# Down products of both mixture FFNs: one fp32 product in place of three split products

## The chip, the cores and the metric

The kernel runs on all eight cores of one Trainium2 chip. Each core works alone on two of the sixteen batches; there is no exchange between cores. The metric is the device time in microseconds of the slowest core. Before the change the median of 3 runs is 418.89 us (418.54 to 419.35).

## The reference

Six residual steps on x of 16 x 256 x 128, all in fp32:

```
x = x + 0.5 * L0_ffn(layernorm(x))
x = x +       L0_attn(layernorm(x))
x = x + 0.5 * L0_ffn(layernorm(x))
x = x + 0.5 * L1_ffn(layernorm(x))
x = x +       L1_attn(layernorm(x))
x = x + 0.5 * L1_ffn(layernorm(x))

L0_ffn: square(relu(x @ fc.T)) @ proj.T    8 experts, top 2, and a shared one, 512 wide
L1_ffn: silu(x @ W_up) @ W_down            64 experts, top 8, and a shared one, 64 wide
```

Each FFN is a shared expert plus the experts weighted by a router. The kernel computes all experts for all tokens and lets the router's weights be zero.

## The kernel before, in words

A core holds its two batches (256 tokens each) as two items. The phases F0, A0, F0, F1, A1, F1 run one after the other, each over both items. F0 and F1 are the FFNs, A0 and A1 the attentions.

An FFN item is cut into units: 18 in F0, 17 in F1. A unit holds two chunks of 128 hidden columns (unit 0 of F1 holds one), so an F0 item has 36 chunks and an F1 item 33. For each chunk TensorE makes an up product (128 hidden rows x 256 tokens) into a PSUM bank, and five units later (LAG) a down product that adds into one accumulator of 128 x 256.

The numbers are kept near fp32 by splitting: a value is a hi part (rounded to fp32r) plus a lo part (the rest). `three` (L1276) makes one product from three fp32r matmuls, hi x hi, hi x lo and lo x hi, which have lines L1280, L1281 and L1282. So a unit of two chunks is six matmuls up and six down.

Between up and down the other engines make h. In F0, ScalarE applies Relu (`act_of`, L741) and Square (`square_of`, L749) into h_f, GpSimd rounds it into hhi (`parts_of_unit`, L614), VectorE subtracts into hlo (`lo_of`, L1107). In F1, ScalarE applies Silu (L741), TensorE spreads the router's weight of the unit's two experts over a bank (`cb`, L1487), VectorE multiplies (`mult_of`, L1155), ScalarE rounds (`hi_of`, L757), and VectorE or GpSimd (L617, units of POOL_LO) subtracts. `down` waits for the lo part.

In F0 the router's weight is applied ahead: for each of four pairs of experts, GpSimd and ScalarE scale xn into xe (`gated_x`, L601 and L719), TensorE turns it (`turn_xe`, L1327), ScalarE rounds it into xehi (L731) and VectorE subtracts into xelo (L1100). The next four units wait for that xelo.

The weights come in pieces of 768 columns through four stage buffers: DMA on SyncE's queue, a hi part by GpSimd (L580) or ScalarE (L791), a lo part by VectorE (L939), and then the buffer is free for the next DMA. Up and down weights lie side by side, so 12 pieces carry F0's weights and 11 F1's. F1's first item waits until all of its pieces are split.

The next item's preparation (mean and variance, rstd on GpSimd, xn on VectorE at L964, turning, router, gates) lies in the current item at fixed units; every engine works through its instructions in the written order. Attention is fp32 throughout: the output products of A0 (`y_part`, L1582) are 16 for each item, 32 in all, each 128 x 128 from an unsplit fp32 `ot` and an unsplit fp32 `wout`.

Of the kernel before, what the change touches and what calls it, by code (L numbers as in the profile page):

```python
# [45 lines left out]
HR = 4  # L46
# [7 lines left out]
STAGES = 4  # L54

PHASES = ("F0", "A0", "F0", "F1", "A1", "F1")
LAST = len(PHASES) - 1
POOL_LO = (6, 7, 9, 10, 11, 13, 14, 15)


def takes(kind, c):


    if kind == "F1":
        return dict(act="act", h="dve", hi="act", lo="pool" if c in POOL_LO else "dve")
    return dict(act="act", h="act", hi="pool", lo="dve")
# [190 lines left out]
def build(nc, x_in, w0_in, router_in, wqkv_in, wout_in, w1_in, bias1_in, const_in, sel_in,  # L257
          wa1_in, bqk1_in, wo1_in, brow1_in, out):
    with ExitStack() as ctx:
# [144 lines left out]
        dma_stage = [sem(f"dma_stage{i}") for i in range(STAGES)]  # L404
        dma_out = sem("dma_out")
# [30 lines left out]
        hi_made = Made("hi", {"act": sem("hi_by_act"), "pool": sem("hi_by_pool")})  # L436
        lo_made = Made("lo", {"dve": sem("lo_by_dve"), "pool": sem("lo_by_pool")})
# [56 lines left out]
        def add_pieces(dram, hi, lo, cols, when):  # L494
            first = len(pieces)
            for n, c in enumerate(range(0, cols, PIECE)):
                size = min(PIECE, cols - c)
# [7 lines left out]

        P0 = add_pieces(w0_in, flat(w0hi), flat(w0lo), NC0 * 256, lambda n: (0, 0, -1 if n < STAGES else CPP * n // 2 - 5))
        PA0 = add_pieces(wqkv_in, wqkv_hi[:], wqkv_lo[:], 3 * HEADS * DH0, lambda n: (0, 1, 3 + 3 * n))
        P1 = add_pieces(w1_in, flat(w1hi), flat(w1lo), NC1 * 256, lambda n: (2, (3 + 3 * n) // NU0, (3 + 3 * n) % NU0))
        PA1 = add_pieces(wa1_in, wa1_hi[:], wa1_lo[:], 1024 + P, lambda n: (3, 0, 8 + 4 * n))
# [13 lines left out]
        def _(sp):  # L523
# [23 lines left out]
            for i in range(P0[1], len(pieces)):  # L547
                piece_in(i)
# [13 lines left out]
        def _(pool):  # L562
# [42 lines left out]
            def parts_of_unit(ph, it, c):  # L605

                g, n = slot(ph, it, c), width(ph, c)
                h, hi, lo = h_f[:, g % HR, 0:n], hhi[:, g % RING, 0:n], hlo[:, g % RING, 0:n]
                if TAKES[g]["hi"] == "pool":
                    pool.wait_ge(*h_made.at(g))  # L610

                    if down_done.past(ph, it, c + 1 - RING):
                        pool.wait_ge(down_done.sem, down_done.at(ph, it, c + 1 - RING))
                    nc.gpsimd.tensor_scalar(hi, h, 1.0, 1.0, ALU.mult, ALU.mult).then_inc(hi_made.by(g), 1)  # L614
                if TAKES[g]["lo"] == "pool":
                    pool.wait_ge(*hi_made.at(g))
                    nc.gpsimd.tensor_tensor(lo, h, hi.bitcast(F32), ALU.subtract).then_inc(lo_made.by(g), 1)  # L617

            def ffn_item(ph, it):
                nxt = following(ph, it)  # L620
                for c in range(UNITS[PHASES[ph]]):
# [16 lines left out]
                    parts_of_unit(ph, it, c)  # L638
# [44 lines left out]
        def _(act):  # L683
# [67 lines left out]
            def hi_of(ph, it, c):  # L751
                g, n = slot(ph, it, c), width(ph, c)
                act.wait_ge(*h_made.at(g))
# [3 lines left out]
                nc.scalar.activation(hhi[:, g % RING, 0:n], h_f[:, g % HR, 0:n], ACT.Copy).then_inc(hi_made.by(g), 1)  # L757
# [55 lines left out]
            def f1_item(ph, it):  # L813
                for c in range(NU1):
# [4 lines left out]
                    if c >= 1:  # L819
                        hi_of(ph, it, c - 1)  # L820
# [958 lines left out]
```

## Time and profile before

| what | value |
|---|---|
| median of 3 runs | 418.89 us |
| the profiled execution, its own time | 419.76 us |
| its span on the slowest core (core 1) | 418.0 us |
| spans of the eight cores | 413.4 to 418.0 us |
| mean granted TensorE clock, by core | 0.971 to 0.983 |
| busy: TensorE, VectorE, ScalarE, GpSimd | 364.0, 298.2, 294.8, 210.3 us |

The stages on core 1, by the starts of the first products: F0 runs until about 88 us, A0 until 147 us, the second F0 until 223 us, the first F1 until 297 us, A1 until 345 us, and the second F1 to the end. A matmul's busy time is the time from its start to its modelled end, and matmuls overlap, so what one costs in a stream is read from the distance between two starts.

### The profile page before, as it was taken

The page shows a single profiled execution, that of the slowest core. Times are in us where ns is not written, and L with a number is a line of the kernel's source. Part 1 is how long each engine was busy: PE and PEld are TensorE (multiplying, and loading weights), DVE is VectorE, ACT ScalarE, POOL GpSimd, SP SyncE. Part 2 cuts the span into 40 slices and gives each one's busy share as a digit, 9 for nine tenths or more (in the row PEclk, how much of TensorE's full clock was granted, in tenths as well). Part 3 has the DMA queues.
Part 4 walks back from the last instruction along what each step waited for, and adds up shares of the span by engine and source line. Part 5 has one row for each costly group of instructions (what it writes and reads, how often), then busy time and mean ns, then how long its engine had stood idle before and what let it go on. Part 6 is the DMA issues. An engine that isn't in the chain of part 4 may idle for free.

```text
span 418.0 us, 8626 instructions; the slowest of 8 cores (413.4 to 418.0 us)
## 1 busy us (share of the span) xinstructions
PE 364.0 (87%) x2868; PEld 320.9 (77%) x2868; DVE 298.2 (71%) x882; ACT 294.8 (71%) x708; POOL 210.3 (50%) x314
## 2 busy tenths in 40 slices
PE   2399889999999889887996998999799989798996
PEld 2298789986777569877996897989567657797995
DVE  4689879836566647986795878855768855868753
ACT  2588689767875549876894676666879965586772
POOL 2679578624444428875661255055558650134153
PEclk9999999999999999996998998999979999999999
DMA  7627402200000001212200100000000000000000
GB/s 170 182 78 196 127 0 77 78 0 2 2 2 2 2 1 41 66 49 75 72 26 0 28 2 0 2 0 2 2 2 2 0 2 2 0 2 0 14 2 13
DMA packets 7998, 13.80 MB, mean 33 GB/s; under 512 B 1329, under 2 KB 4274, under 8 KB 7954
## 3 DMA queue, kind: packets, MB, share of 16 engines
q1 hardware_dynamic: 7954, 13.26, 11.4%
q8 instruction: 23, 0.38, 0.4%
q14 instruction: 21, 0.17, 0.1%
HBM read 12.99 MB, written 0.26 MB: 32 GB/s over the span
## 4 chain that ended last, share of the span: by engine, by line
PE 50%; DVE 22%; issue 11%; POOL 9%; ACT 5%; DMA 2%; SPq 1%; DVEq 0%; POOLq 0%; ACTq 0%
PE bank L1280 11%; PE bank L1281 10%; PE bank L1282 10%; DVE hlo L1107 5%; PE bank L1616 4%; POOL hhi L614 4%; DVE h_f L1155 3%; PE bank L1639 3%; PE bank L1487 2%; PE bank L1605 2%; POOL xe L601 2%; PE bank L1582 2%; DMA stage<-in_w 2%; DVE xn L964 2%; PE bank L1607 2%
## 5 line engine op out<-in xcount | busy, mean ns | idle before, releaser
L741 ACT ACTIVATE r_f<-bank 128x512 f32<-128x512 f32 (+1 forms) x140 | 81.9, 585 | 19.9 <-PE bank L1282 18.8
L1107 DVE TENSOR_TENSOR hlo<-h_f,hhi 128x512 fp32r<-128x512 f32 (+1 forms) x108 | 84.5, 796 | 14.1 <-POOL hhi L614 12.1
L614 POOL TENSOR_SCALAR hhi<-h_f 128x512 fp32r<-128x512 f32 x72 | 60.6, 845 | 28.7 <-ACT h_f L749 27.6
L668 POOL TENSOR_SCALAR probs<-probs,rsums 128x128 f32<-128x128 f32 (+1 forms) x128 | 51.1, 412 | 44.0 <-DVE rsums L1198 43.8
L1155 DVE TENSOR_TENSOR h_f<-bank,r_f 128x512 f32<-128x512 f32 x64 | 43.9, 689 | 37.3 <-PE bank L1487 34.3
L617 POOL TENSOR_TENSOR hlo<-h_f,hhi 128x512 fp32r<-128x512 f32 x32 | 42.1, 1318 | 50.5 <-ACT hhi L757 50.5
L847 ACT ACTIVATE probs<-masked,negmax 128x128 f32<-128x128 f32 (+1 forms) x128 | 53.5, 421 | 19.1 <-DVE negmax L1184 18.6
L757 ACT ACTIVATE hhi<-h_f 128x512 fp32r<-128x512 f32 (+1 forms) x68 | 42.0, 618 | 34.8 <-DVE h_f L1155 33.9
L1184 DVE CUSTOM_DVE_ANT_0 masked<-bank,consts 128x128 f32<-128x128 f32 (+1 forms) x128 | 36.0, 319 | 34.8 <-PE bank L1607 34.3
L1280 PE MATMUL bank<-xehi,w0hi 128*128 128x256 f32 x128 | 39.4, 308 | 10.3 <-DVE xelo L1100 8.1
L749 ACT ACTIVATE h_f<-r_f 128x512 f32<-128x512 f32 x72 | 45.4, 632 | 2.3 <-DVE hlo L1107 0.6
L1280 PE MATMUL bank<-hhi,w0hi 128*128 128x256 f32 x144 | 42.9, 298 | 0.8 <-ACT acc_sb L695 0.8
L1280 PE MATMUL bank<-xthi,w1hi 128*128 128x256 f32 x132 | 39.6, 300 | 4.1 <-DVE w1lo L939 4.1
L1280 PE MATMUL bank<-hhi,w1hi 128*128 128x256 f32 x132 | 42.1, 319 | 0.8 <-ACT acc_sb L695 0.8
L1281 PE MATMUL bank<-hlo,w0hi 128*128 128x256 f32 x144 | 41.0, 285 | 0.0
L1282 PE MATMUL bank<-hhi,w0lo 128*128 128x256 f32 x144 | 41.0, 285 | 0.0
L1281 PE MATMUL bank<-xtlo,w1hi 128*128 128x256 f32 x132 | 38.2, 289 | 0.0
L1282 PE MATMUL bank<-xthi,w1lo 128*128 128x256 f32 x132 | 37.9, 287 | 0.0
L585 POOL TENSOR_TENSOR rstd<-var,nhalf 128x2 f32<-128x2 f32 x12 | 10.5, 877 | 53.2 <-DVE var L959 53.2
L1282 PE MATMUL bank<-xehi,w0lo 128*128 128x256 f32 x128 | 37.2, 291 | 0.0
L1281 PE MATMUL bank<-xelo,w0hi 128*128 128x256 f32 x128 | 37.2, 291 | 0.0
L1281 PE MATMUL bank<-hlo,w1hi 128*128 128x256 f32 x132 | 36.8, 279 | 0.0
(164 smaller groups left out, 1065.7 us busy)
## 6 DMA issues: line engine op xcount, KB each, us to landing
stage<-in_w SPq DMA_DIRECT2D x23, 384.0 KB, 3.3
stage<-in_wqkv SPq DMA_DIRECT2D x4, 384.0 KB, 4.3
wout<-in_wout SPq DMA_DIRECT2D x1, 512.0 KB, 6.4
sel<-in_sel SPq DMA_DIRECT2D x1, 384.0 KB, 7.6
stage<-in_wa SPq DMA_DIRECT2D x1, 384.0 KB, 3.1
x<-in_x SPq DMA_DIRECT2D x2, 128.0 KB, 5.1
wo<-in_wo SPq DMA_DIRECT2D x1, 256.0 KB
out<-x SPq DMA_DIRECT2D x2, 128.0 KB, 2.3
```

The costliest lines, as they stand in the source:

```text
L614: nc.gpsimd.tensor_scalar(hi, h, 1.0, 1.0, ALU.mult, ALU.mult).then_inc(hi_made.by(g), 1)
L617: nc.gpsimd.tensor_tensor(lo, h, hi.bitcast(F32), ALU.subtract).then_inc(lo_made.by(g), 1)
L668: ins = nc.gpsimd.tensor_scalar(p, p, rsums[:, u % PR, t:t + 1], 1.0, ALU.mult, ALU.mult)
L741: nc.scalar.activation(r_f[:, g % RR, 0:n], bank[g % UPB][:, 0:n], func).then_inc(act_made.by(g), 1)
L749: nc.scalar.activation(h_f[:, g % HR, :], r_f[:, g % RR, :], ACT.Square).then_inc(h_made.by(g), 1)
L757: nc.scalar.activation(hhi[:, g % RING, 0:n], h_f[:, g % HR, 0:n], ACT.Copy).then_inc(hi_made.by(g), 1)
L847: ins = nc.scalar.activation(dst, src, ACT.Exp, bias=negmax[:, u % PR, t:t + 1], scale=-1.0, accum_out=sums[:, u % PR, t:t + 1])
L1107: nc.vector.tensor_tensor(hlo[:, g % RING, 0:n], h_f[:, g % HR, 0:n], hhi[:, g % RING, 0:n].bitcast(F32), ALU.subtract).then_inc(lo_made.b ...
L1155: ins = nc.vector.tensor_tensor(h, bank[gate_bank(ph, it, c)][:], r, ALU.mult)
L1280: nc.tensor.matmul(o, whi, vhi, start=start, stop=False)
L1281: nc.tensor.matmul(o, whi, vlo, start=False, stop=False)
L1282: return nc.tensor.matmul(o, wlo, vhi, start=False, stop=stop)
```

## The change

Down products become single matmuls of fp32 operands: the unsplit h (`h0`) and the unsplit down weights (`w0d`, `w1d`). Up products stay as they are. The rounding and subtracting of h goes on all three engines, with hhi, hlo and h_f. Only the up weights are staged and split (7 pieces for F0, the first two of 256 and 512 columns, and 6 for F1). The down weights are brought by DMA straight to their place: six transfers of 768 columns for F0, one of 4224 columns for F1, which SyncE issues once the last product of A0 is done. ScalarE now splits only pieces 0 and 2; all others are GpSimd's. The ring of h keeps six slots; Square and the multiplication now wait for the down product that frees the slot.

```diff
-    return dict(act="act", h="act", hi="pool", lo="dve")
+    return dict(act="act", h="act")
...
+UP0 = (256, 512, 768, 768, 768, 768, 768)
+DOWN0 = 6
...
-        BY_ACT = [0, 2, 5, 8, 11] + [i for i in range(*P1) if (i - P1[0]) % 2 == 0]
+        BY_ACT = [0, 2]
...
+            def down_in(i):
+                sp.dma_start(w0d[:, DOWN0 * i:DOWN0 * i + DOWN0, :].rearrange("p c k -> p (c k)"),
+                             w0d_in[:, DOWN0 * D * i:DOWN0 * D * (i + 1)]).then_inc(dma_down[i], 16)
...
+            sp.wait_ge(y_done.sem, y_done.at(2, 0, 0))
+            sp.dma_start(flat(w1d), w1d_in).then_inc(dma_w1d, 16)
...
-                if g >= HR:
-                    act.wait_ge(*lo_made.at(g - HR))
-                nc.scalar.activation(h_f[:, g % HR, :], r_f[:, g % RR, :], ACT.Square).then_inc(h_made.by(g), 1)
+                if down_done.past(ph, it, c + 1 - RING):
+                    act.wait_ge(down_done.sem, down_done.at(ph, it, c + 1 - RING))
+                nc.scalar.activation(h0[:, g % RING, :], r_f[:, g % RR, :], ACT.Square).then_inc(h_made.by(g), 1)
...
-                pe.wait_ge(*lo_made.at(s))
+                wd = w0d if kind == "F0" else w1d
+                pe.wait_ge(*h_made.at(s))
+                if (ph, it) == (0, 0) and 2 * c % DOWN0 == 0:
+                    pe.wait_ge(dma_down[2 * c // DOWN0], 16)
...
-                    mm = three(acc_of(it), whi[:, ch, 128:256], wlo[:, ch, 128:256], hhi[:, s % RING, cols],
-                               hlo[:, s % RING, cols], start=(c == 0 and n == 0),
-                               stop=(c == UNITS[kind] - 1 and n == len(chunks) - 1))
+                    start, stop = c == 0 and n == 0, c == UNITS[kind] - 1 and n == len(chunks) - 1
+                    mm = nc.tensor.matmul(acc_of(it), wd[:, ch, :], h0[:, s % RING, cols], start=start, stop=stop)
```

On TensorE, the first down products of the program (bank 3, ahead of the up products of unit 6) before:

```order
44 L1280 MATMUL bank<-hhi,w0hi 128x256
45 L1281 MATMUL bank<-hlo,w0hi 128x256
46 L1282 MATMUL bank<-hhi,w0lo 128x256
47 L1280 MATMUL bank<-hhi,w0hi 128x256
48 L1281 MATMUL bank<-hlo,w0hi 128x256
49 L1282 MATMUL bank<-hhi,w0lo 128x256
50 L1280 MATMUL bank<-xehi,w0hi 128x256
```

And now, in the same place (`h_98` is h0):

```order
44 L1376 MATMUL bank<-h_98,w0d 128x256 x2
45 L1266 MATMUL bank<-xehi,w0hi 128x256
46 L1267 MATMUL bank<-xelo,w0hi 128x256
47 L1268 MATMUL bank<-xehi,w0lo 128x256
48 L1266 MATMUL bank<-xehi,w0hi 128x256
```

Six matmuls of a unit's down step became two; the up step behind them is the same.

On VectorE, at the start of the second item of the second F0 (from the last step of its gate to the second xelo) before:

```order
359 L1037 TENSOR_TENSOR gate<-g_m 128x16
360 L1107 TENSOR_TENSOR hlo<-h_f,hhi 128x512 x3
361 L939 TENSOR_TENSOR w1lo<-stage,w1hi 128x768
362 L1107 TENSOR_TENSOR hlo<-h_f,hhi 128x512 x2
363 L1100 TENSOR_TENSOR xelo<-bank,xehi 128x512
364 L1107 TENSOR_TENSOR hlo<-h_f,hhi 128x512
365 L939 TENSOR_TENSOR w1lo<-stage,w1hi 128x768
366 L1107 TENSOR_TENSOR hlo<-h_f,hhi 128x512 x2
367 L1100 TENSOR_TENSOR xelo<-bank,xehi 128x512
```

And now:

```order
321 L1034 TENSOR_TENSOR gate<-g_m 128x16
322 L936 TENSOR_TENSOR w1lo<-stage,w1hi 128x768
323 L1097 TENSOR_TENSOR xelo<-bank,xehi 128x512
324 L936 TENSOR_TENSOR w1lo<-stage,w1hi 128x768
325 L1097 TENSOR_TENSOR xelo<-bank,xehi 128x512
```

Between the gate and the first xelo stood six instructions, and now stands one.

## Rows read from the trace of the kernel before

**Rows 1.** The page, part 1: busy time and instructions of each engine.
```profile
PE 364.0 (87%) x2868; PEld 320.9 (77%) x2868; DVE 298.2 (71%) x882; ACT 294.8 (71%) x708; POOL 210.3 (50%) x314
```

**Rows 2.** Waits of PE in 20.6 to 87 us: waited for, us, times, longest.
```profile
PE bank L1280 <- DVE xelo L1100: 2.6, 2, 1.5
PE bank L1280 <- DVE w0lo L939: 1.3, 1, 1.3
...
PE bank L1327 <- POOL xe L601: 0.4, 1, 0.4
PE bank L1287 <- DVE xn L964: 0.3, 1, 0.3
```

**Rows 3.** Waits of PE in 158 to 420 us, then one of those in A1.
```profile
PE bank L1287 <- DVE xn L964: 5.1, 6, 1.4
PE bank L1280 <- DVE w1lo L939: 4.1, 1, 4.1
PE bank L1280 <- DVE xelo L1100: 4.1, 3, 3.1
PE bank L1336 <- DVE parts L1090: 3.3, 2, 1.9
...
PE bank L1327 <- POOL xe L601: 1.6, 1, 1.6
...
PE bank L1287 <- DVE xn L964: 1.6, 2, 1.1
```

**Rows 4.** Stretches at a granted clock of 0.50 (the third number from the end).
```profile
189.80:196.60 6.80, 5.76 (x27) 5.76 (x28) 4.19 (x7) 3.22 (x6) 3.91 (x6) 0.50 0.29 94
223.90:227.30 3.40, 3.40 (x19) 3.40 (x18) 0.69 (x2) 1.33 (x3) 0.00 (x0) 0.50 0.00 0
258.00:261.40 3.40, 3.40 (x18) 3.40 (x17) 2.11 (x4) 2.96 (x7) 2.53 (x2) 0.50 0.00 0
302.40:309.20 6.80, 6.31 (x33) 4.50 (x33) 5.05 (x27) 4.06 (x18) 3.74 (x10) 0.50 0.01 2
343.40:346.80 3.40, 3.40 (x19) 2.72 (x15) 1.82 (x11) 2.04 (x4) 0.77 (x2) 0.50 0.00 0
```

**Rows 5.** Timeline of VectorE and of PE around the longest xelo wait.
```profile
186.58 1.36 DVE L939 TENSOR_TENSOR w1lo<-stage,w1hi 128x768 fp32r<-128x768 f32 x1
187.87 2.32 DVE L1107 TENSOR_TENSOR hlo<-h_f,hhi 128x512 fp32r<-128x512 f32 x2
190.11 0.68 DVE L1100 TENSOR_TENSOR xelo<-bank,xehi 128x512 fp32r<-128x512 f32 x1
...
190.84 0.58 PE L1280 MATMUL bank<-xehi,w0hi 128*128 128x256 f32 x1 [3.06 <-DVE xelo L1100]
```

**Rows 6.** Timeline of PE, nine split products' starts in F0, then a pair's in F1.
```profile
63.46 0.28 PE L1280 MATMUL bank<-hhi,w0hi 128*128 128x256 f32 x1
...
64.52 0.28 PE L1280 MATMUL bank<-hhi,w0hi 128*128 128x256 f32 x1
...
280.89 0.28 PE L1280 MATMUL bank<-hhi,w1hi 128*128 128x256 f32 x1
...
281.23 0.22 PE L1280 MATMUL bank<-wa_hi,xthi 128*128 128x128 f32 x1
```

**Rows 7.** Fp32 products of A0: the group by form, and one stream of it.
```profile
L1582 PE MATMUL bank<-wout,ot 128*128 128x128 f32 x64 | 8.1, 279 | 0.8 <-ACT ot L888 0.8
...
133.51 1.50 PE L1582 MATMUL bank<-wout,ot 128*128 128x128 f32 x12
```

**Rows 8.** Durations, ns min/median/max: fp32 of 256 and of 128 columns.
```profile
L1639 PE MATMUL bank<-pt,v x128: 379/403/636, 97.4 to 348.8; 128*64 128x256 f32 x64, 128*32 128x256 f32 x64
L1641 PE MATMUL bank<-pt,v x128: 272/273/421, 97.9 to 349.1; 128*64 128x128 f32 x64, 128*32 128x128 f32 x64
```

**Rows 9.** Timeline of PE, two concurrent pairs of fp32 records of 256 columns.
```profile
101.33 0.65 PE L1639 MATMUL bank<-pt,v 128*64 128x256 f32 x4
101.82 0.27 PE L1641 MATMUL bank<-pt,v 128*64 128x128 f32 x1
```

**Rows 10.** The page, part 5: what rounds and subtracts h.
```profile
L1107 DVE TENSOR_TENSOR hlo<-h_f,hhi 128x512 fp32r<-128x512 f32 (+1 forms) x108 | 84.5, 796 | 14.1 <-POOL hhi L614 12.1
L614 POOL TENSOR_SCALAR hhi<-h_f 128x512 fp32r<-128x512 f32 x72 | 60.6, 845 | 28.7 <-ACT h_f L749 27.6
...
L617 POOL TENSOR_TENSOR hlo<-h_f,hhi 128x512 fp32r<-128x512 f32 x32 | 42.1, 1318 | 50.5 <-ACT hhi L757 50.5
...
L757 ACT ACTIVATE hhi<-h_f 128x512 fp32r<-128x512 f32 (+1 forms) x68 | 42.0, 618 | 34.8 <-DVE h_f L1155 33.9
```

**Rows 11.** The page, part 2: what the DMA moved in 40 slices.
```profile
GB/s 170 182 78 196 127 0 77 78 0 2 2 2 2 2 1 41 66 49 75 72 26 0 28 2 0 2 0 2 2 2 2 0 2 2 0 2 0 14 2 13
```

**Rows 12.** Lines of ScalarE over the whole span: what stays in F0.
```profile
L741 ACT ACTIVATE r_f<-bank 128x512 f32<-128x512 f32 (+1 forms) x140 | 81.9, 585 | 19.9 <-PE bank L1282 18.8
...
L749 ACT ACTIVATE h_f<-r_f 128x512 f32<-128x512 f32 x72 | 45.4, 632 | 2.3 <-DVE hlo L1107 0.6
...
L719 ACT ACTIVATE xe<-xn,gate 128x128 f32<-128x128 f32 x32 | 11.0, 392 | 7.8 <-DVE gate L1037 7.8
L731 ACT ACTIVATE xehi<-bank 128x512 fp32r<-128x512 f32 x16 | 9.5, 595 | 5.5 <-PE bank L1327 5.5
```

**Rows 13.** PE by stage: the second item of the second F0 (length, busy, count, clock, DMA).
```profile
182.50:223.10 40.60, 31.67 (x242) 0.92 0.18 54
```

More of the change, by code:

```diff
@@ L285, in build @@
         r = region_a()
-        w0hi = place("w0hi", [P, NC0, 256], F32R, r)
-        w0lo = place("w0lo", [P, NC0, 256], F32R, r)
+        w0hi = place("w0hi", [P, NC0, P], F32R, r)
+        w0lo = place("w0lo", [P, NC0, P], F32R, r)
+        w0d = place("w0d", [P, NC0, D], F32, r)
         r = region_b()
-        w1hi = place("w1hi", [P, NC1, 256], F32R, r)
-        w1lo = place("w1lo", [P, NC1, 256], F32R, r)
+        w1hi = place("w1hi", [P, NC1, P], F32R, r)
+        w1lo = place("w1lo", [P, NC1, P], F32R, r)
+        w1d = place("w1d", [P, NC1, D], F32, r)
         x = place("x", [P, TILES, D], F32)
@@ L404, in build @@
         dma_stage = [sem(f"dma_stage{i}") for i in range(STAGES)]
+        dma_down = [sem(f"dma_down{i}") for i in range(NC0 // DOWN0)]
+        dma_w1d = sem("dma_w1d")
         dma_out = sem("dma_out")
@@ L492, in build, with add_pieces, even, piece_of_unit @@
         pieces, piece_at = [], {}
[L494 to L497, printed above, removed]
+        def add_pieces(dram, hi, lo, sizes, when):
+            first, c = len(pieces), 0
+            for n, size in enumerate(sizes):
                 piece_at.setdefault(when(n), []).append(len(pieces))
                 pieces.append((dram[:, c:c + size], hi[:, c:c + size], lo[:, c:c + size], size))
+                c += size
             return first, len(pieces)
+        def even(cols):
+            return [min(PIECE, cols - c) for c in range(0, cols, PIECE)]
+        def piece_of_unit(c):
+            return 0 if c == 0 else 1 if c < 3 else c // 3 + 1
         def flat(t):
             return t[:].rearrange("p c k -> p (c k)")
[L506 to L509, printed above, removed]
-        BY_ACT = [0, 2, 5, 8, 11] + [i for i in range(*P1) if (i - P1[0]) % 2 == 0]
+        P0 = add_pieces(w0_in, flat(w0hi), flat(w0lo), UP0, lambda n: (0, 0, -1 if n < STAGES else 3 * n - 10))
+        PA0 = add_pieces(wqkv_in, wqkv_hi[:], wqkv_lo[:], even(3 * HEADS * DH0), lambda n: (0, 1, 3 + 3 * n))
+        P1 = add_pieces(w1_in, flat(w1hi), flat(w1lo), even(NC1 * P),
+                        lambda n: (2, (3 + 5 * n) // NU0, (3 + 5 * n) % NU0))
+        PA1 = add_pieces(wa1_in, wa1_hi[:], wa1_lo[:], even(1024 + P), lambda n: (3, 0, 8 + 4 * n))
+        BY_ACT = [0, 2]
         def hi_split(i):
@@ L546, in _ @@
             sp.dma_start(sel[:], sel_in[0:96, 0:2048].rearrange("p (c k) -> p c k", c=16)).then_inc(dma_const, 16)
-            for i in range(P0[1], len(pieces)):
+            for i in range(P0[1], P1[0]):
+                piece_in(i)
+            for i in range(P1[0], P1[0] + 3):
+                piece_in(i)
+            sp.wait_ge(y_done.sem, y_done.at(2, 0, 0))
+            sp.dma_start(flat(w1d), w1d_in).then_inc(dma_w1d, 16)
+            for i in range(P1[0] + 3, len(pieces)):
                 piece_in(i)
@@ L603, in gated_x @@
                 ins.then_inc(xe_ready.sem, 1)
[L605 to L617, printed above, removed]
             def ffn_item(ph, it):
@@ L1374, in down @@
                 s, kind = slot(ph, it, c), PHASES[ph]
-                whi, wlo = (w0hi, w0lo) if kind == "F0" else (w1hi, w1lo)
-                pe.wait_ge(*lo_made.at(s))
+                wd = w0d if kind == "F0" else w1d
+                pe.wait_ge(*h_made.at(s))
+                if (ph, it) == (0, 0) and 2 * c % DOWN0 == 0:
+                    pe.wait_ge(dma_down[2 * c // DOWN0], 16)
                 if c == 0:
@@ L1711 @@
         chunks(f32("L0_ffn_shared_fc"), f32("L0_ffn_shared_proj")),
-        *[chunks(fc[e], proj[e]) for e in range(E0)]], axis=1)
+        *[chunks(fc[e], proj[e]) for e in range(E0)]], axis=1).reshape(P, NC0, 2, P)
+    w0, w0d = (np.ascontiguousarray(w0[:, :, i]).reshape(P, NC0 * P) for i in range(2))
     up1, down1 = f32("L1_ffn_W_up"), f32("L1_ffn_W_down")
@@ L1716 @@
     proj1 = np.concatenate([f32("L1_ffn_Ws_down"), pad.T, down1.reshape(E1 * FF1, D)], axis=0).T
-    w1 = chunks(np.ascontiguousarray(fc1), np.ascontiguousarray(proj1))
+    w1 = chunks(np.ascontiguousarray(fc1), np.ascontiguousarray(proj1)).reshape(P, NC1, 2, P)
+    w1, w1d = (np.ascontiguousarray(w1[:, :, i]).reshape(P, NC1 * P) for i in range(2))
     wq, bq = f32("L1_attn_Wq").reshape(D, KV1, 4, 1, DH1), f32("L1_attn_bq").reshape(KV1, 4, 1, DH1)
@@ L1759 @@
     arrays = {
-        "x": f32("L0_attn_x")[0:BATCHES], "w0": w0, "router": np.concatenate([f32("L0_ffn_router_w").T, f32("L1_ffn_centroids").T], axis=1),
-        "wqkv": f32("L0_attn_Wqkv"), "wout": f32("L0_attn_Wout"), "w1": w1,
+        "x": f32("L0_attn_x")[0:BATCHES], "w0": w0, "w0d": w0d, "router": np.concatenate([f32("L0_ffn_router_w").T, f32("L1_ffn_centroids").T], axis=1),
+        "wqkv": f32("L0_attn_Wqkv"), "wout": f32("L0_attn_Wout"), "w1": w1, "w1d": w1d,
         "bias1": f32("L1_ffn_expert_biases"),
```

47 lines of the change are left out of this document (14 added, 33 removed).

## The prediction

> **What bounds the kernel.** I read the page first. TensorE is busy for 364 of 418 us [rows 1], more than any other engine, so it bounds most stages, and the question for any change is what it adds to TensorE's stream and which of TensorE's waits it ends. So I then read what TensorE waits for, by stretch [rows 2, 3]. The reader is to see that in the FFN stages nearly all of it waits for VectorE: for xelo, for the lo part of weights, for the gate's last step (parts), for xn. The third view, the windows by granted clock [rows 4], shows a second price of such a wait: three times the clock fell to the lower level, 1.2 GHz instead of 2.4, right behind one, for 6.8, 3.4 and 3.4 us. The fourth, the timeline, shows why VectorE was late [rows 5]: the xelo that TensorE stood 3.06 us for is a 0.68 us instruction behind a 1.36 us weight split and two splits of h of 2.32 us. TensorE was held by work that stood ahead in VectorE's written order, not by the xelo itself.
>
> **What a down product costs now.** In F0 nine split products follow at 63.46 to 64.52, which is three threes, so one three takes 0.353 us; in F1 0.34 us [rows 6].
>
> **What it will cost.** No fp32 product of 128 x 128 x 256 is in the trace; the nearest rows are the fp32 products of A0. The program issues 32 of L1582, and the profile has 64 records: one fp32 product is two records [rows 7]. Twelve records last 1.50 us, the last of them 0.279, so one follows another after (1.50 - 0.279) / 11 = 0.111 us, with 128 columns. Going from 128 to 256 columns lengthens an fp32 record by 379 - 272 = 107 ns [rows 8]. A record of 256 columns then takes 2 x 0.107 = 0.214 us if the columns are all that counts, and 0.111 + 0.107 = 0.218 us if what stands above them in L1582 stays; a product twice that, 0.428 to 0.436. From above: two such records in a row took 101.82 - 101.33 = 0.49 us with a wait and a weight load at their start [rows 9]. I take 0.432, since the lower pair is read from streams, and keep 0.428 and 0.49.
>
> The Trainium skill (Perfetto Trace Analysis, Engine Utilization) halves TensorE's output rate for FP32_LOW_HIGH; if that were the whole cost of an fp32 product, it would cost an estimated 0.213 us, and the change would take some 37 us off TensorE where my sum adds 23.5. The records agree with half rate for one record, but there are two of them.
>
> **The sum on TensorE.** F0 has 4 items x 36 chunks = 144, F1 4 x 33 = 132. The change adds 144 x (0.432 - 0.353) + 132 x (0.432 - 0.34) = 11.4 + 12.1 = **+23.5 us**, and nearly all of it counts, as TensorE is the bound in these stages. That the number of matmuls falls is worth nothing, as [rows 8] show the columns to set the pace.
>
> **What goes on the other engines.** All work on h of this kind goes [rows 10]: 84.5 us of VectorE, 102.7 of GpSimd, 42 of ScalarE, besides ten of the 23 FFN weight pieces with a hi and a lo part each. TensorE hides nearly all of this work today, so its own worth is nothing; what counts is what stands behind it in each engine's order. That is the waits: xelo 2.6, w0lo 1.3, xe 0.4 and xn 0.3 in the first F0 [rows 2]; w1lo 4.1, xelo 4.1, parts 3.3, xe 1.6 and xn 5.1 later, of which A1's 1.6 stay [rows 3]. Together 4.6 + 16.6 = 21.2 us. The three falls of the clock behind them ran 13.6 us at half speed, 6.8 us lost [rows 4]. That makes 28.0. What is late next is mostly TensorE itself. But the xn chain (mean, rstd, xn, three engines in turn) and the sigmoid's table loads on ScalarE stay, so I let 2 us of the 28 remain: **-26.0 us**.
>
> **The start.** ScalarE rounds pieces 0 and 2 ahead of the first gate's exponential. The change puts 768 KB of pieces up to piece 2 in place of 1152; at 170 to 182 GB/s [rows 11] that is some 2 us earlier. GpSimd, however, takes piece 3 ahead of the gate's root, and the same bytes lie ahead of piece 3 as before. I take half: **-1.0 us**.
>
> **Costed at nothing.** The six w0d transfers are hidden behind the chain to the first routed unit: the first is asked for only by the sixth unit's turn. All bytes together are as before, and F0's pieces now queue on SyncE with a down transfer between each two. If this cover went, each 384 KB would cost 2 us at the rate above. w1d (2.2 MB, 12 to 13 us at that rate) starts when A0's last product is done, in the first unit of the second F0, and is first needed two items later; the pieces queued behind its wait are needed in F0's second item. GpSimd now splits ScalarE's pieces, but has lost 102.7 us of other work. The new wait of Square and the multiplication for the slot of h is for a down product that TensorE issues one unit earlier, so nothing queues behind it. Constants and wout now come behind the six transfers, 50 us ahead of A0.
>
> Sum: 23.5 - 26.0 - 1.0 = **-3.5 us**. The profiled execution took 419.76 us, which gives 416.3; it stands 0.87 above the median of the runs, so I forecast **415.4 us**.
>
> **Rivals.**
> 1. *ScalarE becomes the bound in F0* (slower). An F0 item keeps 18 Relu of 0.585 and 18 Square of 0.632, 8 xe of 0.392 and 4 xehi of 0.595 [rows 12]: 21.9 + 3.1 + 2.4 = 27.4 us, against TensorE's 36 x (0.353 + 0.432) = 28.3 and some 2 us of turning. Each xehi stands behind Relu in ScalarE's order, as xelo stood behind hlo. If ScalarE runs half a unit late, each of the 16 hand-overs of xe waits about 0.5 us: +8, 423.4 us. It decides once ScalarE needs more per unit than TensorE's 1.57 us. For it: half of its F0 work is untouched. Against it: ScalarE idled 18.8 us waiting for TensorE in Relu alone.
> 2. *The upper price holds* (slower): weight loads of an fp32 product aren't hidden between fp32r products. 276 x (0.49 - 0.432) = +16, 431.4 us. Against it: the stream of L1582, of the same 128-wide weights, holds 0.111.
> 3. *More waits go than I listed* (faster): short gaps below the listed ones, and the two falls of the clock in A1, 10.2 us long and so worth 5.1 [rows 4], which follow from how F1 ends: 409 us.
> 4. *An fp32 product costs one record.* TensorE would do 276 x 0.216 = 59.6 us less than in my sum. F0 would gain only about 1 us an item, to ScalarE's 27.4 plus hand-overs, F1 132 x 0.216 = 28.5: 415.4 - 32.5 = 383 us. Two records for each product speak against it. It is what the Trainium skill's half rate (Perfetto Trace Analysis, Engine Utilization) would make of the time.
> 5. *Direct down weights don't come free*: a w0d transfer ahead of a piece delays it once by 2 us: 417.4 us.
>
> **Chances.** Forecast 0.55, rival 1 0.20, rival 2 0.06, rival 3 0.14, rival 4 0.03, rival 5 0.02. The forecast's own range is 411 to 420: the prices 0.428 to 0.436 make 1.1 either way, the waits some 4. For the whole, 407 to 425 takes in rival 3 down to its value and rival 1, and leaves out rivals 2 and 4 and the tails. About 0.2% (0.84 us) is what a measurement can tell from no change. Faster than that: 0.43 of the forecast, rivals 3 and 4: 0.60. The same: 0.07 of the forecast, a little of rivals 1 and 5: 0.11. Slower: the rest, 0.29. The sum is a small difference of two large terms, which is why the sign is so open.
>
> **What would show it.** Down records: 552 for 276 products, starts 0.216 us apart. TensorE's wait for w1lo gone, that for parts and for xelo in the middle gone, and no low clock between 180 and 260 us. VectorE's busy time below 205 us, GpSimd's about 100. The second item of the second F0, 40.6 us long before [rows 13], some 33. The forecast is wrong if records stand farther apart than 0.22, if ScalarE's Relu no longer waits for TensorE in F0, or if xelo waits remain behind a late xehi.

## The result and the profile after

The changed kernel takes 404.84 us (median of 4 runs, 404.72 to 405.64) against 418.72 for the kernel before (418.48 to 419.35): a ratio of 0.967, interval 0.9654 to 0.9687. It is faster, as forecast, but by 13.9 us instead of 3.5, and lies below the range.

The page of the changed kernel, part 1 and the start of part 4:

```profile
PE 374.0 (93%) x2592; PEld 320.8 (79%) x2592; DVE 198.2 (49%) x764; ACT 253.1 (63%) x631; POOL 97.7 (24%) x209
...
PE 82%; DVE 5%; ACT 4%; issue 3%; POOL 3%; DMA 2%; SPq 1%; ACTq 0%; DVEq 0%; POOLq 0%
```

TensorE is busy 10 us longer than in [rows 1] in a span 14 us shorter, VectorE 100 us less, GpSimd 113 less. The chain that ended last is now TensorE's own work for 82%.

Part 5 of the page, the down products and ScalarE's Relu and Silu:

```profile
L749 ACT ACTIVATE r_f<-bank 128x512 f32<-128x512 f32 (+1 forms) x140 | 82.1, 588 | 75.3 <-PE bank L1268 74.4
L1376 PE MATMUL bank<-h,w0d 128*128 128x256 f32 x288 | 74.1, 379 | 0.4 <-ACT acc_sb L703 0.4
...
L1376 PE MATMUL bank<-h,w1d 128*128 128x256 f32 x264 | 67.6, 380 | 0.0
```

There are 552 records for 276 products. A busy time of 0.379 us is no price, since records overlap; the timeline of TensorE in the first F0 gives the price (start, duration, operation):

```profile
60.74 1.02 PE L1376 MATMUL bank<-h,w0d 128*128 128x256 f32 x4
61.41 0.47 PE L1266 MATMUL bank<-xehi,w0hi 128*128 128x256 f32 x1
...
62.31 1.03 PE L1376 MATMUL bank<-h,w0d 128*128 128x256 f32 x4
```

Four records last 1.02 to 1.03 us, the last of them 0.379, so they start (1.02 - 0.379) / 3 = 0.214 to 0.217 us apart, and a product costs 0.43 us. The up and down steps of a unit repeat after 62.31 - 60.74 = 1.57 us.

The Relu line says that ScalarE waited 74.4 us for TensorE (18.8 in [rows 12]). Both lines hold F1's Silu as well. In the two F0 phases alone Relu waited 9.2 and 5.6 us for TensorE (20 to 86 and 155.5 to 211 us), against 4.2 and 6.1 before (20 to 88 and 157 to 223): ScalarE is not the bound there.

What TensorE still waits for, from 20 to 87 us, then from 155 to 405 us (waited for, us, times, longest):

```profile
PE bank L1266 <- DVE xelo L1097: 1.5, 1, 1.5
PE bank L1376 <- ACT acc_sb L703: 0.2, 1, 0.2
...
PE bank L1273 <- DVE xn L961: 1.6, 2, 1.1
PE bank L1266 <- DVE xelo L1097: 1.4, 1, 1.4
```

Of [rows 2, 3], w0lo, w1lo, parts and xe are gone, and of xn only A1's 1.6 us is left. Of xelo the waits for the first pair of experts of each F0 are left, 1.5 and 1.4 us. Both stood before, as long as now: the first is in [rows 2], and the second, which ends at 156.98 us, lies ahead of the stretch of [rows 3]. The windows of the second F0's second item, of F1's first item, and of two stretches in and behind A1 (length; busy time and count of PE, PEld, DVE, ACT, POOL; granted clock):

```profile
179.80:211.00 31.20, 31.00 (x205) 28.84 (x204) 11.64 (x35) 26.65 (x51) 4.06 (x7) 1.00 0.03 8
211.00:241.70 30.70, 30.70 (x209) 28.01 (x208) 17.59 (x46) 15.91 (x26) 2.47 (x4) 1.00 0.04 10
288.60:295.40 6.80, 6.35 (x31) 4.59 (x33) 4.87 (x26) 4.14 (x17) 3.62 (x9) 0.51 0.00 0
329.60:333.00 3.40, 3.40 (x19) 2.83 (x15) 1.81 (x10) 2.15 (x4) 0.77 (x2) 0.50 0.00 0
```

The item of [rows 13] went from 40.6 to 31.2 us, and TensorE is busy in all but 0.2 of it, at a granted clock of 1.00. The low clocks of the FFN stages [rows 4] are gone; the two of A1 are still there.

### The profile page after: what moved, and what is told of

It reads as the page before. It is cut to its first block, busy times and chain, and to the rows that moved or that the text cites. A ratio compares the mean times of both kernels' runs of the same rounds, so it can differ in the third digit from the quotient of the medians.

```text
span 403.9 us, 7637 instructions; the slowest of 8 cores (398.7 to 403.9 us)
## 1 busy us (share of the span) xinstructions
PE 374.0 (93%) x2592; PEld 320.8 (79%) x2592; DVE 198.2 (49%) x764; ACT 253.1 (63%) x631; POOL 97.7 (24%) x209
## 4 chain that ended last, share of the span: by engine, by line
PE 82%; DVE 5%; ACT 4%; issue 3%; POOL 3%; DMA 2%; SPq 1%; ACTq 0%; DVEq 0%; POOLq 0%
PE bank L1376 29%; PE bank L1266 10%; PE bank L1267 9%; PE bank L1268 9%; PE bank L1604 4%; PE bank L1474 4%; PE bank L1627 3%; PE bank L1570 3%; DMA stage<-in_w 2%; PE bank L1593 2%; PE bank L1313 2%; DVE masked L1170 2%; PE bank L1595 2%; ACT probs L844 1%; PE bank L1629 1%
## 5 line engine op out<-in xcount | busy, mean ns | idle before, releaser
L749 ACT ACTIVATE r_f<-bank 128x512 f32<-128x512 f32 (+1 forms) x140 | 82.1, 588 | 75.3 <-PE bank L1268 74.4
L1376 PE MATMUL bank<-h,w0d 128*128 128x256 f32 x288 | 74.1, 379 | 0.4 <-ACT acc_sb L703 0.4
L1144 DVE TENSOR_TENSOR h<-bank,r_f 128x512 f32<-128x512 f32 x64 | 44.2, 691 | 60.9 <-PE bank L1474 57.8
L1376 PE MATMUL bank<-h,w1d 128*128 128x256 f32 x264 | 67.6, 380 | 0.0
L1376 PEld LDWEIGHTS bank<-h,w0d 128*128 128x128 f32 x288 | 49.2, 189 | 4.7 <-ACT h L757 0.8
L1376 PEld LDWEIGHTS bank<-h,w1d 128*128 128x128 f32 x264 | 45.2, 190 | 4.6
L757 ACT ACTIVATE h<-r_f 128x512 f32<-128x512 f32 x72 | 45.4, 632 | 1.8
L1604 PE MATMUL bank<-consts,probs 128*128 128x128 f32 x192 | 33.2, 294 | 1.8 <-POOL probs L676 1.5
L1266 PEld LDWEIGHTS bank<-xehi,w0hi 128*128 128x128 f32 x128 | 25.3, 197 | 4.7 <-issue 1.9
L1180 DVE COPY pt<-bank 128x384 f32<-128x384 f32 x49 | 26.4, 538 | 1.5 <-PE bank L1604 1.4
L1266 PEld LDWEIGHTS bank<-xthi,w1hi 128*128 128x128 f32 x132 | 25.1, 190 | 2.1 <-issue 0.2
```

Of the source, the lines that this page charges most:

```text
L749: nc.scalar.activation(r_f[:, g % RR, 0:n], bank[g % UPB][:, 0:n], func).then_inc(act_made.by(g), 1)
L757: nc.scalar.activation(h0[:, g % RING, :], r_f[:, g % RR, :], ACT.Square).then_inc(h_made.by(g), 1)
L1144: ins = nc.vector.tensor_tensor(h, bank[gate_bank(ph, it, c)][:], r, ALU.mult)
L1180: nc.vector.tensor_copy(PTS[PHASES[ph]][:, u % 4, :], bank[2 + u % 2][:, 0:384]).then_inc(pt_by_dve.sem, 1)
L1266: nc.tensor.matmul(o, whi, vhi, start=start, stop=False)
L1376: mm = nc.tensor.matmul(acc_of(it), wd[:, ch, :], h0[:, s % RING, cols], start=start, stop=stop)
```

## The experiments

Theory T: the change pays 22 to 23 us of TensorE and gains because the splitting leaves VectorE's, GpSimd's and ScalarE's orders. All runs stand beside runs of the kernel before on the same chip, whose medians were 418.64 to 419.06 us.

**The price alone, each half alone, and the relief alone**

The price (e1) is the kernel before with another product:

```diff
-                    mm = three(acc_of(it), whi[:, ch, 128:256], wlo[:, ch, 128:256], hhi[:, s % RING, cols],
-                               hlo[:, s % RING, cols], ...)
+                    mm = nc.tensor.matmul(acc_of(it), whi[:, ch, 128:256].bitcast(F32),
+                                          hhi[:, s % RING, cols].bitcast(F32), start=start, stop=stop)
```

> The kernel before with one fp32 product in place of the three split ones in both layers' down, its operands the high parts of h and of the weights; every split stays where it was on VectorE, GpSimd and ScalarE and TensorE still waits for the low part (it leaves out what the low parts add to the down products). So the dearer product comes alone. Theory T (the change gains because the splitting leaves the other engines' written orders, and pays 22 to 23 us of TensorE for it): slower than before, 427 to 441, about 432, since a part of the 22 to 23 us falls into waits that are there anyway. Rival P (the price was over-estimated: the new product costs little more in place than the three did): 417 to 422.

Measured: 426.92 us, ratio 1.0207 (1.0178 to 1.0236), so +8.3, just under theory T's range; rival P falls with e4 below.

The change's half for h (e2): its edits of h0, with weights as before and this product:

```diff
+                    mm = nc.tensor.matmul(acc_of(it), whi[:, ch, 128:256].bitcast(F32), h0[:, s % RING, cols], ...)
```

> The kernel before with h left unsplit (the three operations that split a unit of h are gone, the slot and its wait as in the change) and an fp32 product of h with the high part of the down weights; the down weights are still loaded, staged and split in 12 and 11 pieces with the up weights (it leaves out what the low parts of the down weights add). Theory T with nearly all of the relief from h: 404 to 410, about 407. Rival W (the relief is the weights': half as many pieces on VectorE, and ScalarE's pieces gone): 420 to 430.

Measured: 405.86 us, 0.9694 (0.9666 to 0.9721), as theory T has it.

The change's half for the weights (e3):

```diff
+                pe.wait_ge(*lo_made.at(s))
+                    mm = nc.tensor.matmul(acc_of(it), wd[:, ch, :], hhi[:, s % RING, cols].bitcast(F32), ...)
```

> The changed kernel with h split again as before (high part by GpSimd or ScalarE, low part by VectorE or GpSimd, TensorE waits for the low part) and the fp32 product of the unsplit weights with the high part of h (it leaves out what the low parts of h add). Down weights come by DMA, 7 and 6 pieces instead of 12 and 11. Theory T with nearly all of the relief from h: 3 to 6 us below the price alone, 423 to 435. Rival W: 405 to 412.

Measured: 414.36 us, 0.990 (0.9873 to 0.9927), 12.6 below the price alone: more than theory T's 3 to 6, and above rival W's range.

The relief alone (e4), the changed kernel with:

```diff
-                    mm = nc.tensor.matmul(acc_of(it), wd[:, ch, :], h0[:, s % RING, cols], start=start, stop=stop)
+                    hc = h0[:, s % RING, cols]
+                    mm = three(acc_of(it), whi[:, ch, :], wlo[:, ch, :], hc, hc, start=start, stop=stop)
```

> The changed kernel with each fp32 down product as three split-type products again, whose operands are the unsplit h (written rounded) and the up weights' two parts in place of the down weights (so the down products are of other weights; it leaves out the right ones): TensorE's work as before, the other engines' as in the change. Theory T: the price comes off nearly whole where TensorE is the bound, 382 to 390, about 386, and ScalarE takes a little back in F0 where Relu and Square leave it 1.2 us a unit. Rival P: 400 to 405. Rival S (ScalarE bounds F0 as soon as TensorE is cheaper there): 392 to 399.

Measured: 383.41 us, 0.9159 (0.9133 to 0.9184), in theory T's range. Its windows of the same item and of F1's first:

```profile
172.90:201.80 28.90, 28.33 (x242) 28.16 (x241) 11.65 (x35) 26.01 (x51) 4.32 (x8) 1.00 0.05 17
201.80:229.60 27.80, 27.80 (x242) 26.98 (x241) 17.58 (x46) 16.19 (x26) 2.48 (x4) 1.00 0.04 11
```

These four give the account. With TensorE's work unchanged, the relief is 418.66 - 383.41 = 35.2 us; the price is 404.84 - 383.41 = 21.4 us. Before the relief only 8.3 of the price showed; I put the other 13 us down to waits that were there anyway (in the profiles TensorE is idle for 46.1 us in e1 and 54.0 before). From the price alone, unsplit h takes off 21.1 us, unsplit weights 12.6, both 22.1: either alone does more than half of the work, and h alone all but 1.0, which the intervals of e2 and of the change don't part from nothing. That ScalarE has 26.0 us of work in an item of 28.9 and TensorE still loses almost nothing there speaks against rival S.

**One layer alone**

e5 keeps F1 as before. e6 also gives GpSimd all low parts of F1 but the last, and the high parts of the 11 weight pieces:

```diff
+POOL_LO = (6, 7, 9, 10, 11, 13, 14, 15)        (e5)
+POOL_LO = (0, 1, 2, 3, 4, 5, 6, 7, 8, 9, 10, 11, 12, 13, 14, 15)        (e6)
+                    if kind == "F0":
+                        mm = nc.tensor.matmul(acc_of(it), w0d[:, ch, :], h0[:, s % RING, cols], ...)
+                    else:
+                        mm = three(acc_of(it), w1hi[:, ch, 128:256], w1lo[:, ch, 128:256], hhi[...], hlo[...], ...)
```

> The change in layer 0 alone: F0 as in the changed kernel, F1 as in the kernel before (h split by ScalarE, VectorE and GpSimd, down weights staged and split in 11 pieces, three products). Theory T, by stages of the two traces: F0 gives the whole of its 13 to 14 us, F1 keeps its waits and does not pay its 11 to 12 us: 402 to 407, about 404, no slower than the whole change. Rival L (the gain is layer 1's as much as layer 0's): 409 to 414.

> As the layer 0 alone, but in F1 GpSimd takes the low part of every unit's h but the last (64 instead of 32 operations of about 1.3 us, in units of 1.7 us), and the high part of all the 11 pieces of layer 1's weights, so VectorE is left with its product with the gates. Theory T (F1's waits come from what stands on VectorE, so they go without the dearer product): 395 to 401, about 398. Rival G (GpSimd at 1.3 of 1.7 us a unit is late itself, or the chain through ScalarE's high part is what TensorE waits for): 402 to 408.

Measured: 405.90 us, 0.9691 (0.967 to 0.9713), and 404.13 us, 0.9644 (0.9627 to 0.9662): the first is theory T's, the second rival G's. Layer 0 carries the gain; the change of layer 1 is worth nothing that the intervals part, so its price and its relief cancel. More room on VectorE in F1 gave 1.8 us, not 8; e6 and the whole change aren't told apart.

**The splitting put back on idle data**

In the changed kernel, operations of the same kind and place, on a buffer of zeros, with nobody waiting for the result. e7: VectorE's part, waiting for h. e8: everything, each waiting for the one ahead in its chain.

```diff
+            def lo_back(ph, it, c):
+                dve.wait_ge(*h_made.at(slot(ph, it, c)))        (e8: hi_made)
+                nc.vector.tensor_tensor(back_dve[:, b, 0:n], back_in[:, 0:n], back_in[:, 0:n], ALU.subtract)
```

> The changed kernel with 108 operations of VectorE put back where the low parts of h stood, on data that nobody uses, each waiting for its unit's h as it did in effect before; TensorE does not wait for them. Theory T with VectorE's length as the cause: a part of the waits comes back, 407 to 413, about 409. Rival C (the waits came from the chain over two engines, the low part standing behind a high part that GpSimd or ScalarE makes late): 404 to 406.

> The changed kernel with the whole splitting of h put back on data that nobody uses: 72 high parts on GpSimd, 68 on ScalarE, the low parts on VectorE (108) and GpSimd (32), each waiting as before for the one ahead in its chain; TensorE does not wait for them. Theory T (what costs is what stands behind them in their engines' orders): close to the changed kernel with h split, 410 to 415, about 412. Rival D (what cost was TensorE's own wait for the low part): 404 to 407.

Measured: 405.49 us, 0.9671 (0.9643 to 0.9699), no change from the changed kernel; and 413.17 us, 0.9861 (0.9837 to 0.9884), +8.3 from it. So 75 us of work on VectorE cost nothing, and the whole, waited for by nobody, nearly as much as a real split of h (414.36 in e3). I read this as the hand-over from engine to engine within a split (theory C); the runs below refute it.

**The splitting written later**

If other work stood behind a split that waits, a split written later should free it:

```diff
-                    if c >= 1:
-                        lo_of(ph, it, c - 1)
+                    if c >= 2:
+                        lo_of(ph, it, c - 2)
...
-                    if c >= 1:
-                        hi_of(ph, it, c - 1)
+                    if c >= 2:
+                        hi_of(ph, it, c - 2)
```

> The kernel before, nothing added and nothing taken away, with the splitting of h written one or two units later in each engine's order, so that its inputs are there when its turn comes: in F0 GpSimd's high part behind the next unit's work and VectorE's low part two units behind instead of one; in F1 ScalarE's high part two units behind and the low part three. TensorE does the three cheap products. Theory C (what cost was that other work stood behind a split that waited for another engine): most of the waits go without the dearer product, 395 to 409, about 401, below the changed kernel. Rival B (VectorE's busy time as such, 33.8 us of the 40.6 of the second F0's second item, keeps the waits): 413 to 420.

> The change in layer 0 alone (405.9 us), with layer 1's split of h written later in the orders as in the run above. Theory C: F1's waits go without the dearer product, 394 to 402, about 398. Rival G (the chain through ScalarE and GpSimd makes TensorE's lagged down product itself wait once the split stands later): 404 to 412.

> The changed kernel with the whole splitting put back on data that nobody uses (413.2 us), now written later in the orders in the same way. Theory C: the same operations cost little as soon as nothing stands behind a wait, 404 to 408, about 406. Rival B (the operations' own time on GpSimd, VectorE and ScalarE): 411 to 415.

Measured: 424.48 us, 1.0131 (1.0093 to 1.017); 413.92 us, 0.9885 (0.9846 to 0.9924); 409.43 us, 0.9772 (0.9734 to 0.9809). The last gives back 3.7 of the 8.3, which lies between its two theories; the two real ones got slower, beyond the ranges of both. TensorE's waits in F1's second item of e10:

```profile
PE bank L1305 <- DVE hlo L1163: 5.5, 3, 3.4
PE bank L1361 <- DVE parts L1115: 0.2, 1, 0.2
```

The wait for parts fell to 0.2 (1.9 in this item of e5), and one for hlo took its place: five units between up and down are too few for a split that stands three units late. These runs moved the wait and can't decide on theory C.

**GpSimd's part alone, and splits without a hand-over**

e12 puts back only GpSimd's 104 operations, waiting for h. e13 puts back whole splits, a unit's high and low part on the same engine; e14 and e15 do that for real in the kernel before and in F1 of e5.

```diff
+        one = "pool" if c in POOL1 else "dve"
+        return dict(act="act", h="dve", hi=one, lo=one)
+    one = "pool" if c in POOL0 else "dve"
+    return dict(act="act", h="act", hi=one, lo=one)
```

> The changed kernel with GpSimd's part of the splitting alone put back on data that nobody uses (72 high parts in F0, 32 low parts in F1, each waiting only for its unit's h); nothing of it on VectorE and ScalarE, and nobody waits for it. VectorE's part alone cost at most 0.7 us, the whole chain 8.3. Theory C (the cost needs the chain over two engines: VectorE standing at a low part whose high part is late, and both slowing each other while they run together): 404 to 407, about 405.5. Rival G (the 8.3 us are GpSimd's: xe and rstd stand behind a high part that waits for ScalarE): 410 to 414.

> The changed kernel with the whole splitting put back on data that nobody uses, as in the chain run (413.2 us), but each unit's high and low part on one engine: GpSimd takes 7 of F0's 18 and 10 of F1's 17 units whole, VectorE the others; ScalarE none. Each waits only for its unit's h; no part waits for another engine's part. Theory C (the cost is the chain over two engines): 404 to 408, about 406. Rival O (the cost is that both engines are busy at the same time, however the work is cut, or that the work as a whole is too much): 410 to 416.

> The kernel before with three split products and every split of h made whole by one engine, 7 of F0's 18 and 10 of F1's 17 units by GpSimd, the others by VectorE; ScalarE no longer splits. Theory C: a good part of the waits goes though TensorE's work stays cheap, 400 to 412, about 406. Rival O (VectorE, which now makes high parts as well, is the bound in the second F0's second item and the first F0's first, where its work was already 33.8 of 40.6 and 26.6 of 29.0 us): 414 to 426.

> The change in layer 0 alone (405.9 us), and layer 1's h split whole by one engine, 10 of 17 units by GpSimd, 7 by VectorE, none by ScalarE. Theory C: F1 loses its chain and keeps the cheap products, 393 to 401, about 397, below the changed kernel. Rival O (VectorE is too full in F1: 0.69 us for the product with the gates, 1.3 for a split, in units of 1.6): 403 to 411.

Measured: 404.55 us, 0.9661 (0.9638 to 0.9683); 420.52 us, 1.0041 (1.0026 to 1.0056); 439.15 us, 1.048 (1.0458 to 1.0501); 416.49 us, 0.9959 (0.9941 to 0.9977). GpSimd alone costs nothing either. But without any hand-over the cost is 15.7 us, not 1: theory C falls as far as these runs go. All three also lie above rival O's ranges, and they have more work (306.6 us on VectorE and 234.3 on GpSimd in e13, 283.4 and 195.7 in e8).

The last pair keeps the operations and places of e8 and takes away only the hand-over:

```diff
-                dve.wait_ge(*hi_made.at(slot(ph, it, c)))
+                dve.wait_ge(*h_made.at(slot(ph, it, c)))
...
-                    pool.wait_ge(*hi_made.at(g))
+                    pool.wait_ge(*h_made.at(g))
```

> The changed kernel with VectorE's 108 low parts and GpSimd's 72 high and 32 low parts both put back on data that nobody uses, in their old places, each waiting for its unit's h alone, so without any hand-over between the two; none on ScalarE. Alone, the first cost at most 0.7 us and the second nothing. Theory O (the cost is both engines loaded at the same time, as they slow each other and each is late where the other is waited for): 409 to 414, about 411. Theory C (the hand-over within a split): 404 to 407.

> As the run above, and ScalarE's 68 high parts of F1 back as well: all 280 operations of the chain run (413.2 us), each waiting for its unit's h alone. Theory O: 411 to 415, about that run's 413. Theory C: 405 to 408.

Measured: 411.41 us, 0.9817 (0.9792 to 0.9842), without ScalarE; 412.29 us, 0.9851 (0.983 to 0.9872), with it, both as theory O has it. Theory C is refuted: the hand-over is worth 0.9 us of 8.3, within the intervals. VectorE's part alone costs at most 0.7 us, GpSimd's nothing, both together 6.6 us. These runs all have unsplit down weights; what the weights' pieces cost on each engine, no run separates.

The rows show both engines working more slowly. By line, xcount | busy us, mean ns; the changed kernel, then e7, e12 and e16:

```profile
L1144 DVE TENSOR_TENSOR h<-bank,r_f 128x512 f32<-128x512 f32 x64 | 44.2, 691 | 60.9 <-PE bank L1474 57.8 <-ACT r_f L749 3.1
L624 POOL TENSOR_SCALAR xe<-xn,gate 128x128 f32<-128x128 f32 x32 | 13.5, 434 | 7.7 <-PE bank L1313 4.8 <-DVE gate L1034 2.9
L961 DVE TENSOR_SCALAR xn<-x,mv,rstd 128x128 f32<-128x128 f32 x24 | 9.1, 419 | 4.2 <-POOL rstd L608 4.1
```

```profile
L1123 DVE TENSOR_TENSOR back_dve<-back_in 128x512 fp32r<-128x512 f32 x104 | 73.4, 719 | 10.9 <-ACT h L770 10.6
L637 POOL TENSOR_SCALAR xe<-xn,gate 128x128 f32<-128x128 f32 x32 | 20.7, 659 | 4.0 <-DVE gate L1050 3.9
```

```profile
L653 POOL TENSOR_SCALAR back_pool<-back_in 128x512 fp32r<-128x512 f32 x72 | 45.5, 634 | 45.9 <-ACT h L792 45.6
L642 POOL TENSOR_SCALAR xe<-xn,gate 128x128 f32<-128x128 f32 x32 | 15.8, 502 | 2.1 <-DVE gate L1081 2.1
L1008 DVE TENSOR_SCALAR xn<-x,mv,rstd 128x128 f32<-128x128 f32 x24 | 11.7, 529 | 5.7 <-POOL rstd L626 5.6
```

```profile
L1154 DVE TENSOR_TENSOR back_dve<-back_in 128x512 fp32r<-128x512 f32 x104 | 81.3, 800 | 5.8 <-ACT h L792 5.7
L653 POOL TENSOR_SCALAR back_pool<-back_in 128x512 fp32r<-128x512 f32 x72 | 58.4, 818 | 26.7 <-ACT h L792 26.4
L1203 DVE TENSOR_TENSOR h<-bank,r_f 128x512 f32<-128x512 f32 x64 | 43.8, 689 | 36.8 <-PE bank L1536 32.5 <-ACT r_f L784 4.3
L642 POOL TENSOR_SCALAR xe<-xn,gate 128x128 f32<-128x128 f32 x32 | 22.5, 711 | 2.1 <-DVE gate L1081 2.1
```

Together the low part goes from 719 to 800 ns, GpSimd's high part from 634 to 818, and xe from 434 to 711. On core 1 from 20 us on, TensorE's waits in e16 then have a line for xe that neither e7 nor e12 has there, and more of xn than their 2.1 and 2.3:

```profile
PE bank L1335 <- DVE xn L1008: 4.1, 6, 1.1
...
PE bank L1375 <- POOL xe L642: 3.0, 4, 1.4
```

So xe, which stands behind the high parts on GpSimd, comes late only when VectorE is loaded as well. Whether the longer operations do this alone, or the two full orders as well, no run separates.

## Why the prediction missed

**Price of a product: right.** 552 records, 0.214 to 0.217 us apart, 0.43 us a product, as taken from the streams [rows 7, 8]. Rivals 2 (0.49) and 4 (one record) are out. The Trainium skill's half rate (Perfetto Trace Analysis, Engine Utilization) halves the output rate for FP32_LOW_HIGH. The rows agree for one record (0.214 to 0.217 us, against 0.353 / 3 = 0.118 for a split one), but there are two to a product.

**The sum on TensorE: +23.5 forecast, +21.4 measured.** F1's part came out near its forecast, and F0's was sized too high. Two stretches of core 1, the first F0 phase and the second item of the first F1, in the changed kernel and then in e4:

```profile
19.10:85.10 66.00, 65.78 (x416) 61.18 (x416) 18.89 (x53) 51.35 (x97) 11.64 (x19) 1.00 0.23 68
240.35:277.13 36.78, 36.78 (x244) 32.94 (x242) 15.78 (x32) 13.30 (x26) 1.95 (x3) 1.00 0.00 1
```

```profile
19.10:79.90 60.80, 60.21 (x490) 59.51 (x490) 18.80 (x53) 50.56 (x97) 11.68 (x19) 1.00 0.25 73
228.14:261.47 33.33, 33.33 (x282) 31.89 (x280) 15.76 (x32) 13.35 (x26) 1.97 (x3) 1.00 0.00 1
```

In the F1 stretch TensorE is busy without a gap in both kernels, and its 39 down products cost 3.45 us more, 0.088 each, against 0.432 - 0.34 = 0.092 forecast. At that price F1's 132 make 11.7 of the 12.1 forecast. The first F0's 72 products cost 5.2 us more, 0.072 each, against 0.079; with F1 at 11.7, F0's 144 are left with some 9.7 of the 11.4. A product costs 0.43 us there too, but e4 waits 1.1 us for acc_sb in F0 where the change waits 0.4, so not all of the difference shows. The rest of F0's shortfall is not traced.

**The waits that go: the step that failed.** Forecast -26.0 and -1.0 for the start, measured -35.2. The mechanism was right, and all of the list went but the first xelo wait of 1.5 us. What failed is the size of the term: idle times, added up, are not what the waits cost, and the list was short. Core 1, from which it was read, lost 418.0 - 379.8 = 38.2 us (the eight cores 35.3 on average), 11.2 more than forecast. The kernel before, in the first F0's first item and in the two items of the last F1 (windows, as above):

```profile
20.40:49.50 29.10, 26.58 (x192) 25.35 (x193) 26.66 (x55) 21.49 (x42) 21.45 (x24) 1.00 0.52 145
345.30:379.10 33.80, 30.65 (x249) 27.55 (x248) 24.12 (x66) 22.36 (x39) 7.15 (x6) 0.98 0.00 1
379.10:407.70 28.60, 26.41 (x224) 24.93 (x224) 19.52 (x32) 20.59 (x38) 10.84 (x9) 1.00 0.02 6
```

The same items with the same TensorE work in e4, on the same core:

```profile
19.10:43.40 24.30, 24.28 (x192) 24.30 (x193) 10.20 (x36) 21.09 (x42) 6.43 (x11) 1.00 0.46 132
313.90:344.80 30.90, 29.71 (x249) 26.96 (x248) 19.94 (x63) 16.44 (x27) 0.71 (x1) 1.00 0.00 1
344.80:370.60 25.80, 25.80 (x225) 24.99 (x225) 10.97 (x18) 10.36 (x18) 0.00 (x0) 1.00 0.02 7
```

They lost 4.8, 2.9 and 2.8 us, of which I had listed 1.6, 1.4 and 1.4 (the xelo wait that stayed ends at 20.37 us, just ahead of the first window). PE's busy time fell too, from 26.58 to 24.28 us for the same 192 matmuls: part of the waiting counts as busy. TensorE's order is the same in both kernels, so this can be read from the starts. The matmul ahead of the longest xelo wait [rows 5] before, then the same two matmuls in e4, where nothing is waited for:

```profile
187.50 0.28 PE L1282 MATMUL bank<-hhi,w0lo 128*128 128x256 f32 x1
```

```profile
174.57 0.28 PE L1268 MATMUL bank<-h,w0lo 128*128 128x256 f32 x1
174.69 0.28 PE L1266 MATMUL bank<-xehi,w0hi 128*128 128x256 f32 x1
```

Before, the second starts 190.84 - 187.50 = 3.34 us behind the first, in e4 0.12. So the wait cost 3.22 us and not its idle 3.06: the matmul ahead counts as busy for 0.28 us, though the next of a stream would start after 0.12. The waits for w1lo and parts moved the starts by the same 0.16 us more than listed (4.29 for 4.13 and 2.08 for 1.92). Added up by these starts, the 38.2 us of core 1 are:

| term | forecast | by the starts |
|---|---|---|
| the start | 1.0 | 1.3 |
| listed waits: 21.2 us of idle time, 19.8 of it in the 15 that went | 21.2 | 22.3 |
| let remain | -2.0 | in the line above |
| nine waits of the FFNs not listed: 2.9 us of idle time | 0 | 4.6 |
| falls of the clock in the FFNs | 6.8 | 5.6 |
| matmuls of the FFNs closer together elsewhere | 0 | 3.5 |
| behind the last matmul | 0 | 0.9 |
| all | 27.0 | 38.2 |

Of the nine, one for x (1.1 us, 0.5 in e4), one for cwt (0.6) and three for acc_sb (0.3 each) stood in the view of waits of their stages, and I had left them out. The clock gave less than forecast, as its fall at 189.8 us began inside the xelo wait (PE busy 5.76 of 6.80 us in [rows 4]). What made matmuls stand closer together elsewhere, no run separates.

Of rival 3 (chance 0.14, 409 us), the short waits were right and the clock in A1 was not: its falls are still there.

**Why VectorE was late: half right.** [rows 5] showed work ahead in VectorE's order, and that work is the cause. But with the down weights unsplit, e7 shows that the low parts of h alone in that order cost next to nothing (+0.7 us); it takes GpSimd's part at the same time (e16, +6.6). And e2 shows that the down weights' pieces alone cost little, too (+1.0), while e3, which takes them off beside a split h, gains 12.6 on e1. So the loads add up, and no single one of them makes VectorE late.

**The start, and what was costed at nothing: right.** The first product of the routed experts starts 0.8 us earlier on the average of the eight cores (19.34 for 20.14 us, from 1.4 earlier to 0.1 later on single ones), where 1.0 was forecast. The down transfers delayed nothing: TensorE's wait list has none (rival 5). Rival 1 didn't come: Relu waits for TensorE in both F0 phases. The 18.8 us of [rows 12] that were held against it were misread, as the group holds F1's Silu too; F0's part is 10.3 us.

**What would show it.** All of it came as listed but one line: the item of [rows 13] took 31.2 us, not 33. Two xelo waits remain behind xehi, which was named as a sign of being wrong, but they are the two that stood before, and as long.

## What to carry to other kernels

Don't add up a list of waits to say what a stage loses: here the list and the clock had 28 us, and the core that they were read from lost 38. Where a matmul overlaps the next, each wait costs more than its idle time (0.16 us here), and many short ones add up; the distance between starts, compared with that in a stream, holds both. Price the two sides of a trade in separate kernels, one with the dearer work alone and one with the relief alone: here they gave +8.3, -35.2 and, from the two kernels with the relief, a price of 21.4. Take work from VectorE and GpSimd as a pair, since either may be loaded for nothing and both together not.

## What was not expected of the hardware

Operations of VectorE and GpSimd lengthen each other: xe on GpSimd takes 434 ns in the changed kernel and 659 beside VectorE's subtractions (e7); xn on VectorE 419 ns and 529 beside GpSimd's added operations (e12). What reads a PSUM bank as one of two inputs, h<-bank, stayed at 689 to 691 ns in the changed kernel, e7, e12 and e16.

The Trainium skill (SBUF — State Buffer, Who interferes with whom) says that the two share one pair of ports as an exclusive lock, that an operation of VectorE with two inputs in SBUF contends with GpSimd's reads, and one with a single SBUF input outside the two-port modes does not. The rows of these two agree: the subtractions have two SBUF inputs, and h<-bank has one. xn has one tensor as input and lengthened as well; which mode it ran in, no run shows.

A version that beats both kernels clearly was not found: e6 at 404.13 us is within the interval of the change. e4 says what one would be worth: 383.4 us, if TensorE had its cheap products and the other engines their relief.
